# Two attention and two mixture layers in one launch: token-major down products weighted at the sum, second scores from raw x, a new load and step order

## The edit

- The down product of a hidden tile has the hidden tile stationary and the down weights moving, so its output has tokens on partitions. Each expert (a "unit") has its own 128 columns in bank 6 or 7; a group (`dn`) of up to four units fills a bank.
- A `comb` step on DVE multiplies such a term by the gate, one number per token, and adds it to x. In layer 0 that replaces all gate spreading; in layer 1 it does so for the tiles that lie in one expert, and seven tiles (1, 2, 4, 5, 6, 8, 9) keep it, on DVE. `y`, `yT`, `inner` and POOL's part are gone. Bank reuse waits for the `comb` steps of the group two before.
- The second attention's scores come from x before its layernorm: `wiT` is centred over its features in `A1`, and the factor rstd * any * scale is applied where the maximum is taken. MASKED becomes -1e30. The normed x is added where the sum is scaled.
- The first `xnT`, `qk` and `stats` are split by pair. `second_w` moves from ScalarE's queue to SyncE's, behind pair 0's columns; rows are loaded in thirds; 0.3 MB of gate-spreading weights is no longer loaded, and part of another such load neither.
- The steps are in a new order, with six `warm` steps (three products of ones each) for three, and the tiles whose silu is made by tanh are listed.

```diff
+UNITS = [[([t], t) for t in range(E)] + [([E, E + 1], None)],
+         [([0], 0), ([3], 2), ([7], 5), ([10], 7), ([1, 2, 4, 5, 6, 8, 9], None), ([11, 12, 13], E)]]
+GATED_TILES = UNITS[1][4][0]
...
+    warm:0 stats:0,0 warm:3 stats:0,1 warm:1 fuse:0 norm:0,0 xnT:0,0 norm:0,1 xnT:0,1 qk:0 qk:1 score:0,0,0 score:0,0,2
+    score:0,0,1 fuse:1 max:0,0,2 max:0,0,0 max:0,0,1 qs kc rows top:0,0 exp:0,0,0 exp:0,0,2 vc s2 exp:0,0,1 flip:1,1,0
...
+    comb:0,5,0 tile:0,1,1 hu:0,0,1 comb:0,3,0 tile:0,2,1 hu:0,1,1 dn:0,2 comb:0,4,0 comb:0,7,0 comb:0,6,0 tile:0,9,1
+    hu:0,2,1 dn:0,4 tile:0,8,1 comb:0,7,1 comb:0,6,1 xnT:2,0 hu:0,9,1 hu:0,8,1 dn:0,5 qw:0 stats:2,0 comb:0,1,1
+    comb:0,2,1 fac:0 dn:0,6 score:1,0,1 comb:0,0,1 score:1,0,0 max:1,0,1 score:1,0,2 comb:0,8,1 max:1,0,0 xnT:2,1
+    max:1,0,2 qw:1 top:1,0 stats:2,1 exp:1,0,2 norm:2,0 exp:1,0,1 fac:1 score:1,1,1 score:1,1,2 exp:1,0,0 score:1,1,0
+    norm:2,1 max:1,1,2 turn:1,0,2 max:1,1,1 turn:1,0,1 max:1,1,0 turnd:1,0,0 top:1,1 sum:1,0,2 exp:1,1,2 sum:1,0,1
+    exp:1,1,1 exp:1,1,0 sum:1,0,0 avg:1,0 turnd:1,1,2 on:1,0 turn:1,1,0 turn:1,1,1 o1:0 sum:1,1,2 sum:1,1,0 sum:1,1,1
...
+    hu:1,0,1 tile:1,12,1 innerd:1,9 comb:1,5,0 comb:1,1,0 hu:1,11,1 hu:1,12,1 dn:1,4 dn:1,5 comb:1,4,1 comb:1,1,1 dn:1,2
+    comb:1,5,1 comb:1,0,1 warm:2 comb:1,4,0
...
+GROUPS = [
+    [[(0, 0), (1, 0), (2, 0), (8, 0)],
+     [(3, 0), (4, 0), (5, 0)],
+     [(6, 0), (7, 0)],
+     [(3, 1), (4, 1), (5, 1)],
+     [(6, 1), (7, 1)],
+     [(0, 1), (1, 1), (2, 1)],
+     [(8, 1)]],
+    [[(5, 0), (0, 0), (1, 0)],
+     [(2, 0), (3, 0)],
+     [(4, 0)],
+     [(2, 1), (3, 1)],
+     [(4, 1)],
+     [(0, 1), (1, 1), (5, 1)]],
+]
...
+        def await_tail(eng, *tail):
+
+            k = TAILS.index(tail)
+            if k < len(TAIL_BANKS):
+                return
+            kind, layer, which = TAILS[k - len(TAIL_BANKS)]
+            if kind == "sum":
+                eng.wait_ge(on_done, due("avg", layer, which))
+            else:
+                for s in range(PAIRS):
+                    reads = [combs_through(layer, unit, s) for unit, pair in GROUPS[layer][which] if pair == s]
+                    if reads:
+                        eng.wait_ge(comb_done[s], max(reads))
...
             sp.dma_start(first_w[:, :], d["first_w"]).then_inc(first_in, 16)
             for c in range(3):
                 load_cols(0, c)
+            sp.dma_start(second_w[:, 0:n_second], d["second_w"]).then_inc(second_in, 16)
             sp.dma_start(selT[:, :], d["selT"]).then_inc(sel_loaded, 16)
-            for half in range(2):
-                load_rows(1, half)
             sp.dma_start(third_w[:, :], d["third_w"]).then_inc(third_in, 16)
-            for half in range(2):
-                load_rows(0, half)
+            for s in (1, 0):
+                for c in range(3):
+                    for half in range(2):
+                        load_rows(s, half, c)
...
             sp.dma_start(mask_u8[:, :], d["mask"]).then_inc(mask_in, 16)
-            sp.dma_start(spread0[:, :, :], d["spread0"]).then_inc(spread_in[0], 16)
...
-                await_copy(sp, f"yT1,{s}")
+                sp.wait_ge(comb_done[s], len(COMBS[0][s]) + len(COMBS[1][s]))
...
-                elif kind == "inner":
-
-                    layer, t, *pair = at
-                    M, sl = tile_rows(layer, t), span(*pair)
-                    for made in parts("tile", layer, t, pairs=pairs_in(sl)):
-                        await_copy(pool, made)
-                    await_copy(pool, fill_of(kind, *at))
-                    h = hu[0:M, t, real_columns(sl)]
-                    pool.tensor_tensor(h, h, gate_rows[0:M, t, real_columns(sl)], ALU.mult
-                                       ).then_inc(gated, 1)
...
-            def down_product(layer, t, *pair):
-                M, sl = tile_rows(layer, t), span(*pair)
-                b = int(pair == (1,))
-                same = DOWNS[layer][b]
-                first, last = (("down", layer, t, *pair) == same[k] for k in (0, -1))
-                if first:
-                    pe.wait_ge(down_in[layer], 16)
-
-                    pe.wait_ge(on_done, due("avg", layer, b))
-                if routed(layer, t):
-                    for step in gatings(layer, t, pairs_in(sl)):
-                        if step[0] == "inner":
-                            pe.wait_ge(gated, due(*step))
+            def group_of_downs(layer, q):
+
+                pe.wait_ge(zeroed, 8)
+                pe.wait_ge(down_in[layer], 16)
+                await_tail(pe, "dn", layer, q)
+                bank = ps[:, TAIL_BANKS[tail_bank("dn", layer, q)], :]
+                for k, (unit, s) in enumerate(GROUPS[layer][q]):
+                    tiles, _ = UNITS[layer][unit]
+                    for t in tiles:
+                        M = tile_rows(layer, t)
+                        if layer and t in GATED_TILES:
+                            for made in parts("innerd", layer, t, pairs=[s]):
+                                await_copy(pe, made)
                         else:
-                            await_copy(pe, fill_of(*step))
-                else:
-                    for made in parts("tile", layer, t, pairs=pairs_in(sl)):
-                        await_copy(pe, made)
-                mm = pe.matmul(ps[:, SUM_BANKS[b], real_columns(sl)], down[layer][0:M, t, :],
-                               hu[0:M, t, real_columns(sl)], start=first, stop=last)
-                if last:
-                    mm.then_inc(y_done[b], 1)
+                            for made in parts("tile", layer, t, pairs=[s]):
+                                await_copy(pe, made)
+                        mm = pe.matmul(bank[:, k * D:(k + 1) * D], hu[0:M, t, 2 * s:2 * s + 2, :].rearrange("p n q -> p (n q)"),
+                                       down[layer][0:M, t, :], start=t == tiles[0], stop=t == tiles[-1])
+                mm.then_inc(dn_done, 1)
...
                 elif kind == "xnT":
-                    pe.wait_ge(xn_done, due("norm", *at))
-                    transposes(name, [xn[:, s, :] for s in pairs_in(span(*at[1:]))])
+                    if at[0] == 2:
+                        pe.wait_ge(comb_done[at[1]], len(COMBS[0][at[1]]))
+                    else:
+                        for s in pairs_in(span(*at[1:])):
+                            pe.wait_ge(xn_done, due("norm", at[0], s))
+                    transposes(name, [(x if at[0] == 2 else xn)[:, s, :] for s in pairs_in(span(*at[1:]))])
...
-                elif kind == "yT":
-                    layer, s = at
-                    pe.wait_ge(y_read[s], layer + 1)
-                    transposes(name, [yT[:, columns(span(s))]])
...
-            act.dma_start(second_w[:, 0:n_second], d["second_w"]).then_inc(second_in, 16)
...
+                elif kind == "qw":
+                    copy(name, qk[:, columns(span(*at))])
...
                 elif kind == "any":
                     dve.wait_ge(mask_in, 16)
-                    step(dve.tensor_reduce(any_col[0:S, :], mask_u8[0:S, :], X, ALU.max))
-                    dve.tensor_scalar(any_diag[0:S, :], W["ident"][0:S, 0:HALF], any_col[0:S, 0:1], None,
-                                      ALU.mult).then_inc(diag_done, 1)
-                elif kind == "anyrow":
-                    wait_filled("any")
-                    dve.tensor_copy(any_row[:, :], ring("any")[:, 0:HALF]).then_inc(emptied("any"), 1)
-                    await_copy(dve, "any")
+                    step(dve.tensor_reduce(any_col[:, :], mask_u8[:, :], X, ALU.max))
+                elif kind == "center":
+
+                    wait_apart(third_in, 16)
+                    step(dve.bn_stats(center_stats[:, :], W["wiT"]), wait_apart)
+                    step(dve.bn_aggr(center_mv[:, :], center_stats[:, :]))
+                    dve.tensor_scalar(wiTc[:, :], W["wiT"], center_mv[:, 0:1], None, ALU.subtract).then_inc(center_done, 1)
+                elif kind == "fac":
+
+                    s, = at
+                    dve.wait_ge(rstd_done, due("stats", 2, s))
+                    step(dve.tensor_scalar(fac[:, s:s + 1], rstd[:, s:s + 1], any_col[:, 0:1], SCALE, ALU.mult, ALU.mult),
+                         wait_apart)
...
+                        less, scale = penalty[:, c, :], fac[:, s:s + 1]
                     else:
-                        dve.wait_ge(zeroed, 4)
-                        less = zeros[:, :]
+                        dve.wait_ge(zeroed, 3)
+                        less, scale = zeros[:, :], 1.0
...
+                    if layer:
+                        dve.wait_ge(xn_done, due("norm", 2, s))
+                        ins = dve.scalar_tensor_tensor(out=on[:, s, :], in0=bank, scalar=rtotal[:, s:s + 1], in1=xn[:, s, :],
+                                                       op0=ALU.mult, op1=ALU.add)
+                    else:
+                        ins = dve.tensor_scalar(on[:, s, :], bank, rtotal[:, s:s + 1], None, ALU.mult)
```

(126 more changed lines are left out.)

144 lines of the change are left out of this document (68 added, 76 removed).

## What the kernel has to compute

```python
x = x + L0_xattn(layernorm(x), ctx)      # 8 projections, two softmaxes, a gate
x = x + L0_ffn(layernorm(x))             # 8 routed experts (top 2) + 2 shared tiles
x = x + L1_xattn(ctx, ctx, layernorm(x), wi, mask)
x = x + L1_ffn(layernorm(x))             # 8 routed experts of 176 rows + a shared one of 352

# L0_ffn, with xt the normed x
y = 0
for e in range(8):
    h = silu(xt @ w1[e].T) * (xt @ w3[e].T)
    y = y + gate_e[:, None] * (h @ w2[e].T)
z = silu(xt @ sw1.T) * (xt @ sw3.T) @ sw2.T
# L1_xattn: q, k = q @ wi, k @ wi; all 56 queries see the same keys
scores = where(mask, q @ k.T / sqrt(128), -1e10)
return q + softmax(scores) @ v
```

## The kernel as it stood

| | |
|---|---|
| measured time | 105.82 us median of 3 (105.28 to 116.05) |
| span of the profiled execution, slowest core | 103.6 us (cores 100.2 to 103.6) |
| the three timed executions | 105.82, 116.05, 105.28 us |
| PE busy | 92.5 us, 89% |
| PE weight loads busy | 71.4 us, 69% |
| DVE busy | 57.3 us, 55% |
| ACT busy | 40.4 us, 39% |
| POOL busy | 12.2 us, 12% |
| read from memory | 11.82 MB, done by about 41 us |
| chain that ended last | PE 76%, DVE 11%, issue 4%, DMA 3%, POOL 2% |

### Profiler output for the unedited kernel

One profiled execution on the slowest core, in us unless ns is written; L12 is line 12 of the kernel. 1 busy time (PEld: TensorE's weight loads), 2 busy tenths in 40 slices (PEclk: granted clock), 3 DMA queues, 4 the chain that ended last, 5 costly groups with the idle time before them and its releaser, 6 DMA issues.

```text
span 103.6 us, 1914 instructions; the slowest of 8 cores (100.2 to 103.6 us)
## 1 busy us (share of the span) xinstructions
PE 92.5 (89%) x652; PEld 71.4 (69%) x652; DVE 57.3 (55%) x210; ACT 40.4 (39%) x105; POOL 12.2 (12%) x33
## 2 busy tenths in 40 slices
PE   6879999799999987889998689799997799999990
PEld 6769723595388965789997321348885799998980
DVE  0230207489793686877774653364435779868211
ACT  3111100893363502574522330969131458454310
POOL 6020020000000002200211210000002200006900
PEclk9999999999999999999999975999999999999999
DMA  1999999999999997000000000000000000000001
GB/s 28 225 261 285 295 356 323 347 331 335 318 335 325 330 257 214 17 0 0 0 6 3 0 0 0 0 0 0 6 3 0 0 0 0 6 0 0 0 0 51
DMA packets 3384, 12.06 MB, mean 116 GB/s; under 512 B 336, under 2 KB 1872, under 8 KB 3120
## 3 DMA queue, kind: packets, MB, share of 16 engines
q1 hardware_dynamic: 3088, 11.03, 34.1%
q10 hardware_dynamic: 288, 0.92, 3.1%
HBM read 11.82 MB, written 0.13 MB: 115 GB/s over the span
## 4 chain that ended last, share of the span: by engine, by line
PE 76%; DVE 11%; issue 4%; DMA 3%; POOL 2%; ACT 1%; DVEq 0%; ACTq 0%; POOLq 0%
PE ps L512 18%; PE ps L483 14%; PE ps L468 12%; PE ps L474 10%; PE ps L534 9%; PE ps L501 8%; DMA x_in<-in_x 3%; POOL rstd L444 2%; PE ps L669 2%; DVE any_col L865 2%; DVE xn L810 2%; DVE stats L799 1%; PE ps L544 1%; DVE mv L802 1%; DVE on L915 1%
## 5 line engine op out<-in xcount | busy, mean ns | idle before, releaser
L512 PE MATMUL ps<-xnT,up 128*128 128x112 f32 (+2 forms) x136 | 21.5, 309 | 0.7 <-issue 0.7
L512 PEld LDWEIGHTS ps<-xnT,up 128*128 128x128 f32 (+1 forms) x136 | 19.6, 189 | 1.1 <-issue 1.0
L483 PE MATMUL ps<-cols,qk 128*64 128x500 f32 x48 | 15.3, 762 | 0.9 <-DVE qk L1047 0.9
L534 PE MATMUL ps<-hu,down 128*128 128x112 f32 (+2 forms) x64 | 11.9, 320 | 0.4 <-POOL hu L459 0.4
L501 PE MATMUL ps<-rows,pT 125*64 125x128 f32 (+1 forms) x192 | 12.0, 276 | 0.0
L501 PEld LDWEIGHTS ps<-rows,pT 125*64 125x64 f32 (+1 forms) x192 | 10.3, 137 | 1.0 <-issue 0.7
L1015 DVE SCALAR_TENSOR_TENSOR hu<-sg,ps 128x112 f32<-128x112 f32 (+2 forms) x34 | 9.9, 315 | 2.1 <-ACT sg L749 1.7
L534 PEld LDWEIGHTS ps<-hu,down 128*128 128x128 f32 (+1 forms) x64 | 9.8, 191 | 1.0 <-POOL hu L459 0.6
L444 POOL TENSOR_TENSOR rstd<-var,minus_half 128x1 f32<-128x1 f32 (+1 forms) x7 | 4.0, 571 | 52.1 <-DVE var L804 52.1
L749 ACT ACTIVATE sg<-ps 128x224 f32<-128x224 f32 (+2 forms) x25 | 7.4, 318 | 5.8 <-PE ps L512 5.3
L459 POOL TENSOR_TENSOR hu<-hu,gate_rows 128x224 f32<-128x224 f32 (+1 forms) x10 | 5.5, 563 | 25.1 <-ACT gate_rows L694 25.1
(11 more groups left out here) (143 smaller groups left out, 119.6 us busy)
## 6 DMA issues: line engine op xcount, KB each, us to landing
rows<-in_ctx SPq DMA_DIRECT2D x4, 768.0 KB, 15.8
up<-in_up SPq DMA_DIRECT2D x1, 1760.0 KB, 28.1
cols<-in_ctxT SPq DMA_DIRECT2D x3, 500.0 KB, 10.3
up<-in_up SPq DMA_DIRECT2D x1, 1280.0 KB, 20.3
down<-in_down SPq DMA_DIRECT2D x1, 896.0 KB, 27.9
second_w<-in_second_w ACTq DMA_DIRECT2D x1, 770.0 KB, 8.3
down<-in_down SPq DMA_DIRECT2D x1, 640.0 KB, 22.7
spread<-in_spread SPq DMA_DIRECT2D x1, 336.0 KB, 27.3
```

What stands on the lines that cost most here:

```text
L483: mm = pe.matmul(ring(name)[HALF * half:HALF * half + HALF, 0:CHUNK], qk[:, s * PAIR + HALF * half:s * PAIR + HALF * half + HALF], cols[:, ...
L512: mm = pe.matmul(ring(name)[0:M, part * n:part * n + n], up[layer][:, part, t * 128:t * 128 + M], xs, start=True, stop=True)
L534: mm = pe.matmul(ps[:, SUM_BANKS[b], real_columns(sl)], down[layer][0:M, t, :], hu[0:M, t, real_columns(sl)], start=first, stop=last)
```

## On the chip

New time over old: 0.9022, so faster.

The changed kernel takes 95.61 us (median) against 105.82 us: a ratio of 0.9022, with a 95% interval of 0.8966 to 0.9079. The profiled execution spans 93.0 us on its slowest core, against 103.6. Ratios and intervals leave out executions in which one die had a lower granted clock or the time was clearly longer; medians are of all executions.

A forecast was written before the change was run, and what follows sets the result against it. PE was taken to bound the kernel, busy for 89% of the span. From 105.6 us: seam -3, end -1.2, earlier starts and mask path -1, DVE +0.5, giving 100.9 us, between 97.8 and 104.6.

The forecast's parts named there:

- PE's own work: Whole kernel: down products cost about 2.6 us more, dropped spreads, turns and spare product save about 3 us; about even.
- The token-major products: Down products: 16 joint ones become 32 of 128 columns, estimated 0.24 us each; 48 cost about 2.6 us more in all.
- A spread product that goes: Gate spreading on PE: 19 of 26 spreads go, each about 0.1 us of chain.
- The end of the first attention: Mask path ahead of the first expert layer: made shorter; with earlier starts of pair 0's scores, perhaps 1 us gained.
- The start: First scores of the kernel: pair 0's start earlier; with the shorter mask path, perhaps 1 us gained.
- The seam: Between the layers: raw-x scores take the norm off the path, pair 1's last down products fill it; 3 us gained.
- The clock: Scores behind the seam: 12 records 1.5 us too long at granted clock 0.72; in the slower case it falls again.
- DVE: Gating and sums: 30 adds, 9 us, against about 6 us taken away, in stages 80% busy; costs 0.5 us.
- The rival of the forecast: Down groups waiting for DVE's banks hold PE 0.3 us or more at 13 groups, clock falls: 107.8 us; slower: 0.07.
- The end: After 100.0 us: copy, turn and add of the sum took 1.6 us; one add remains, 1.2 us less.

## Review

### Why the forecast of 100.9 us was too high, and what made 95.6

The forecast had the direction and the place of most of the gain right, and less than half its size: 4.7 us against 10.2 us measured. The main cause of the outcome is that from pair 1's first scores to the end of the second attention TensorE waits less, has less to do and keeps its clock. The three stages there, the first attention from there on, the first expert layer with its seam and the second attention, went from 16.6 to 13.3, from 19.1 to 15.6 and from 18.9 to 15.9 us, 9.7 us together. In the last two, the idle time of the expert layer fell from 2.38 us to about 1.3 us that products of ones fill, the gate spreading of layer 0 is gone (2.26 us busy), the granted clock of the second attention rose from 0.91 to 1.00 (1.8 us), and its products stand in longer runs (1.2 us). Two parts of the change were taken back alone: with the scores from the normed x the kernel took 100.03 us instead of 95.61; with layer 0's gates spread over the hidden rows it took 99.7 and 98.7 us. These losses are not shares of the gain, since each also makes waits that the kernel before did not have or had filled.

The step that failed is PE's own work, which the forecast put at even, together with the first attention, which it put at 1 us. Beside the seam and the end, the first expert layer gave 1.8 us (3.4 less 1.7 of waits in the seam), the second attention 1.2 us (3.0 less 1.8 of clock) and the second expert layer -0.3 us, 2.7 us where the forecast had nothing; and the first attention gave 3.3 us.

- **PE's own work, forecast as even.** This step failed in three places. The token-major products were taken at 2.6 us more; by the windows of the two expert layers the down products' busy time went from 5.53 and 5.96 us to 5.78 and 6.98 us, so 1.3 us more. A spread product that goes was priced at PE's 0.1 us. With the spreading put back in layer 0, the stage from the first tile to the second attention took 4.1 us longer on the median core; on a core at full clock 2.2 of 4.0 us were work and 1.8 waits, most of them for the split and turn of the gates (1.34 us). Weighting at the sum lets the first down products run before the router is done: they start 0.9 us before the gates are made. And the order of the products had no price: the old kernel at full clock is busy for 16.33 us in the second attention and the changed one for 15.07, with 151 records in both. Four transposes by themselves are busy for 0.66 us, twelve in a row for 1.53.
- **The end of the first attention, forecast at 1 us with the start.** This term was too small as well: the stage gave 3.3 us. With the mask's maximum and the first norm put back late, 1.2 us of that return and the kernel takes 96.96 us. The rest is in the two traces: pair 1's scores need 0.4 us less in one run, the mask's spare product of 0.42 us is gone, and two chunks of four transposes, 1.2 us, run before the stage begins. These were read and not tried.
- **The start.** Pair 0's scores start 3.3 us earlier, yet pair 1's start at 22.7 and 22.8 us, so the start gave nothing. It now holds the two chunks of transposes, and PE waits for loads in it: on the slowest core 2.0 us for columns, and after that the clock is at 0.50 and 8 score records take 3.60 us. On two cores that kept their clock they take 1.90, but there PE then waits 1.57 and 0.61 us for the second weights.
- **The seam, forecast at 3 us.** The mechanism and the size were right: raw x is turned and multiplied while pair 1's down products run, and the norm runs beside it. The four waits of the old seam came to 1.7 us, and the clock to 1.8 us, as products of ones put into these waits show: the second attention then takes 17.1 us instead of 18.9. Taking the raw scores back in the new order cost more, 4.4 us, because pair 1 then waits for its norm too, 1.5 us, which it did not in the old order.
- **The clock.** The old kernel was busy for 1.17 of 2.00 us and then 0.99 of 1.88 us ahead of the scores, in waits of about 0.4 us each, and was granted 0.50 from 62 to 64 us. By the rule of the Trainium skill, "TensorE: Matmul & The Clock Gate", What's actually happening, the gate is set by how busy PE has been, and half rate is the state without activity. The trace agrees with the two levels; here the clock fell behind several short waits, with no long one.
- **The load queue, given no term of its own.** With the second weights beside pair 0's columns again, the kernel takes 97.62 us. The new load order is no gain over the old start, but the new step order would lose 2 us without it. The Trainium skill says in "DMA: Bandwidth & Descriptors", Issuing engines are not separate DMA queues, that DMAs issued by different engines run on the same 16 DMA engines and interleave. The trace agrees: with both loads in flight the first scores waited 2.00 us for their columns instead of not at all, and the next ones started at 14.39 instead of 11.93 us.
- **DVE, forecast to cost 0.5 us.** It cost nothing where it was feared. DVE is busy for 62.1 us instead of 57.3, but in the first expert layer for 13.79 against 13.78 us, in a shorter stage, and no wait of PE on a `comb` step is in the profile. The rival of the forecast, PE held up by two banks at each group of down products, did not come. Its 107.8 us was not added up either: 13 waits of 0.3 us give 3.9, and 3.0 us more have no term but the clock.
- **The end, forecast at 1.2 us.** From the last down product to the end it went from 3.6 to 2.9 us, so 0.7: copy, turn and add became one add, but the two output transfers still follow.

What stays open: no run isolates the order of turns and sums in the second attention. The second expert layer, 21.2 and 21.5 us, gained nothing, although it spreads 7 tiles where it spread 14; its down products cost 1.0 us more.

### What to carry to other kernels

Price the removal of a small product by the chain of steps that it ends, not by its own time: look for what its consumer could do earlier without it. Where the matrix engine has several waits of a few tenths in a row, read the granted clock of the stage behind them too, and fill them with independent work, or, if there is none, with idle products: here these cost nothing inside a wait (19.0 and 19.1 us of the stage with and without them). Put products of one kind in a row. A new step order and a new load order should be tried together: here the new order with one load in its old place was 2 us slower.

### What the runs showed that was not expected

- The clock falls after short waits in a row, without a long one. It fell behind four waits of 0.38 to 0.45 us on all eight cores of the kernel before, and stayed whole on all eight when these were filled. In the changed kernel without its fillers it fell behind one wait of 1.3 us on three of the eight cores; the other five had the same wait and kept their clock.
- At the start it depends on the core. In one execution of the changed kernel, all eight cores wait 0.5 to 2.6 us for the columns; cores 0 and 3 keep 1.00, and their next 8 score records take 1.90 us, while core 7 falls to 0.50 and needs 3.60 us for them. Cores 0 and 3 kept the clock through waits of 1.44 and 1.63 us; on core 6 it stood at 0.50 before its wait of 0.52 us had begun, so the wait for the columns is not all of the reason there.
- The same products take longer in short runs: 16 records of the attention sums alone are busy for 1.09 us, and 48 in a row for 2.84, not 3.27.
- A DVE maximum over 1500 bytes a partition takes 1.71 us on 56 partitions and on 128 alike, in the kernels before and after.
